# Expert rows laid out by partition, and the 53 odd rows first in the combination

## The edit

Node j*128 + p now has row p*25 + j of its half of the table, so that one partition's four tiles of a chunk are 4 KB in one piece; the index table for the scatter is computed for that order in its own tile. The chunk of 53 rows becomes the first to be loaded, combined and stored, and each of its transfers is split into one of 48 and one of 5 rows.

```diff
-        nc.gpsimd.iota(spareI[:], pattern=[[P, SLOTC]], base=(2 * NT + 1) * P, channel_multiplier=1).then_inc(iotas, 1)
+        nc.gpsimd.iota(spareI[:], pattern=[[P, SLOTC]], base=2 * NT * P + 1, channel_multiplier=1).then_inc(iotas, 1)
...
-        c.link(nc.vector.scalar_tensor_tensor(empty[:], owner[:, 1, :], 0.5, spare[:], ALU.is_lt, ALU.mult))
-        c.mark(nc.vector.scalar_tensor_tensor(second[:], row[:], -float(P), second[:], ALU.add, ALU.add))
-        c.mark(nc.vector.scalar_tensor_tensor(empty[:], row[:], -float(P), empty[:], ALU.add, ALU.add))
-        c.join()
-        nc.vector.tensor_scalar(gatherI[:], second[:], 0.0, None, ALU.max)
-        nc.vector.tensor_copy(scatterI[:], empty[:])
+        c.mark(nc.vector.scalar_tensor_tensor(empty[:], owner[:, 1, :], 0.5, spare[:], ALU.is_lt, ALU.mult))
+        c.link(nc.vector.scalar_tensor_tensor(mixed_row[:], owner[:, 0, :], float(NT), owner[:, 1, :], ALU.mult, ALU.add))
+        c.link(nc.vector.scalar_tensor_tensor(row[:], row[:], -float(P), second[:], ALU.add, ALU.add))
+        nc.vector.tensor_scalar(gatherI[:], row[:], 0.0, None, ALU.max)
+        c.mark(nc.vector.scalar_tensor_tensor(mixed_row[:], mixed_row[:], -1.0, empty[:], ALU.add, ALU.add))
+        c.link(nc.vector.tensor_scalar(second[:], second[:], -(P - 1.0) / P, None, ALU.mult))
+        c.link(nc.vector.tensor_tensor(mixed_row[:], mixed_row[:], second[:], ALU.add))
+        nc.vector.tensor_copy(scatterI[:], mixed_row[:])
...
+    order = [CHUNKS - 1, *range(CHUNKS - 1)]
+    tail = ((0, NTAIL // 16 * 16), (NTAIL // 16 * 16, NTAIL))
...
-        for m in range(CHUNKS):
+        for m in order:
             tiles = min(MC, NT - m * MC)
             for k in range(2):
-                lo = (k * NT + m * MC) * P
+                rows = io["mixed"][k * NT * P:(k + 1) * NT * P, :].rearrange("(p j) d -> p j d", p=P)
                 if tiles == MC:
-                    sp.dma_start(z[k][:, m * MC:m * MC + MC, :], io["mixed"][lo:lo + W, :].rearrange("(j p) d -> p j d", p=P)).then_inc(z_in[m], 16)
+                    sp.dma_start(z[k][:, m * MC:m * MC + MC, :], rows[:, m * MC:m * MC + MC, :]).then_inc(z_in[m], 16)
                 else:
-                    sp.dma_start(z[k][0:NTAIL, NT - 1, :], io["mixed"][lo:lo + NTAIL, :]).then_inc(z_in[m], 16)
-        for m in range(CHUNKS - 1):
-            sp.wait_ge(out_ready, m + 1)
+                    for lo, hi in tail:
+                        sp.dma_start(z[k][lo:hi, NT - 1, :], rows[lo:hi, NT - 1, :]).then_inc(z_in[m], 16)
+        sp.wait_ge(out_ready, 1)
+        for lo, hi in tail:
+            sp.dma_start(io["out"][(NT - 1) * P + lo:(NT - 1) * P + hi, :], xN[lo:hi, NT - 1, :]).then_inc(out_done, 16)
+        for n, m in enumerate(order[1:]):
+            sp.wait_ge(out_ready, n + 2)
             sp.dma_start(io["out"][m * W:m * W + W, :].rearrange("(j p) d -> p j d", p=P), xN[:, m * MC:m * MC + MC, :]).then_inc(out_done, 16)
-        sp.wait_ge(out_ready, CHUNKS)
-        sp.dma_start(io["out"][(NT - 1) * P:N, :], xN[0:NTAIL, NT - 1, :]).then_inc(out_done, 16)
-        sp.wait_ge(out_done, 16 * CHUNKS)
+        sp.wait_ge(out_done, 16 * (CHUNKS - 1 + len(tail)))
...
-        for m in range(CHUNKS):
+        for m in order:
             tiles = min(MC, NT - m * MC)
-            dve.wait_ge(z_in[m], 32)
+            dve.wait_ge(z_in[m], 32 if tiles == MC else 32 * len(tail))
```

More of the change, by code:

```diff
@@ L1340, in route_nodes @@
     row = a.sb("row", [P, SLOTC])
+    mixed_row = a.sb("mixed_row", [P, SLOTC])
     empty = a.sb("empty", [P, SLOTC])
```

## What the kernel has to compute

```python
rh = jax.nn.relu(features @ router_w1 + router_b1)
expert_logits = jax.nn.softmax(rh @ router_w2 + router_b2, axis=-1)
top_w, top_i = jax.lax.top_k(expert_logits, TOP_K)          # TOP_K = 2 of 6
routing_weights = jax.nn.softmax(top_w, axis=-1)
h1 = jax.nn.relu(jnp.einsum('bsd,edh->bseh', features, expert_w1) + expert_b1)
h2 = jax.nn.relu(jnp.einsum('bseh,ehf->bsef', h1, expert_w2) + expert_b2)
expert_out = jnp.einsum('bsef,efo->bseo', h2, expert_w3) + expert_b3
sel = jnp.take_along_axis(expert_out, top_i[:, :, :, None], axis=2)
combined = jnp.sum(sel * routing_weights[..., None], axis=2)
...
x = x + combined
```

## The kernel as it stood

| | |
|---|---|
| time, median of 3 | 1114.01 us (1113.73 to 1114.73) |
| the profiled execution | 1117.18 us, span 1115.5 us |
| DVE busy, whole span | 696.6 us (62%) |
| PE busy, whole span | 826.7 us (74%) |
| last DMA landing to expert_rows | about 1079.2 us |
| last operation of VectorE | 1105.39 us, 0.48 us long |

### One profiled run, no edit

One profiled execution on the slowest core, in us unless ns is written; L12 is line 12 of the kernel. 1 busy time (PEld: TensorE's weight loads), 2 busy tenths in 40 slices (PEclk: granted clock), 3 DMA queues, 4 the chain that ended last, 5 costly groups with the idle time before them and its releaser, 6 DMA issues. The chain is left out here.

```text
span 1115.5 us, 14868 instructions
## 1 busy us (share of the span) xinstructions
PE 826.7 (74%) x3686; PEld 533.6 (48%) x3686; DVE 696.6 (62%) x1797; ACT 507.4 (45%) x1260; POOL 559.2 (50%) x591
## 2 busy tenths in 40 slices
PE   4599448678777777877767774889968269999950
PEld 2366234344444454544434442434455158888840
DVE  7666438778788787887877878832265822222226
ACT  0233566566575665666656621121136324444410
POOL 2011577777777777777777703100000047777720
PEclk9799659988899888898998986989969579999985
DMA  5011664444344344434333300090002012333348
GB/s 172 10 48 48 155 206 111 108 109 108 108 109 110 109 108 108 110 109 109 108 108 109 108 14 1 0 313 1 0 20 99 1 54 94 93 95 95 92 126 264
DMA packets 66872, 107.35 MB, mean 96 GB/s; under 512 B 16473, under 2 KB 49262, under 8 KB 66798
## 3 DMA queue, kind: packets, MB, share of 16 engines
q0 software_dynamic: 25728, 71.99, 23.2%
q1 hardware_dynamic: 41070, 34.50, 9.8%
HBM read 88.73 MB, written 17.72 MB: 95 GB/s over the span
## 5 line engine op out<-in xcount | busy, mean ns | idle before, releaser
L600 POOL DMA_INDIRECT steps_rows<-node_table,plan_step_srcI x416 | 396.5, 953 | 135.5 <-issue 124.6
L970 PE MATMUL steps_psHome<-steps_rows,steps_hotHome 128*128 128x272 f32 x832 | 309.0, 485 | 62.8 <-DVE edges_home L756 31.2
L756 DVE TENSOR_TENSOR edges_home<-edges_home,steps_psHome 128x272 f32 x416 | 179.9, 432 | 95.1 <-PE steps_psHome L970 69.8
L970 PEld LDWEIGHTS steps_psHome<-steps_rows,steps_hotHome 128*128 128x128 f32 x832 | 154.5, 219 | 147.7 <-DVE edges_home L756 80.5
L644 ACT ACTIVATE steps_away<-plan_iota,plan_negRel 128x128 bf16<-128x128 f32 x416 | 132.0, 390 | 0.0
L835 DVE TENSOR_TENSOR steps_rows<-steps_rows,steps_psExp 128x1024 f32<-128x1024 f32 x104 | 126.2, 1214 | 0.3 <-ACT steps_psExp L671 0.3
L1759 POOL DMA_INDIRECT experts_xg<-x_rows,dense_gatherI x60 | 68.1, 1136 | 94.6 <-POOLq L1938 76.7
L679 ACT CAST steps_hotHome<-steps_hot 128x512 f32<-128x512 bf16 x104 | 64.2, 617 | 65.0 <-PE steps_psHome L970 65.0
L1766 POOL DMA_INDIRECT expert_rows<-experts_zo,dense_scatterI x60 | 59.6, 993 | 35.7 <-DVE experts_zo L1820 25.7
L251 PE MATMUL project_psQKV<-nodes_wqkv,project_xnT_ring 128*128 128x512 f32 (+1 forms) x200 | 71.2, 501 | 0.0
L1820 DVE TENSOR_TENSOR experts_zo<-experts_psE,dense_eb 128x256 f32<-128x256 f32 x60 | 25.5, 424 | 66.5 <-PE experts_psE L1876 66.5
(11 more groups left out here) (307 smaller groups left out, 1296.3 us busy)
## 6 DMA issues: line engine op xcount, KB each, us to landing
steps_rows<-node_table,plan_step_srcI POOLq DMA_INDIRECT x416, 2.8
experts_z<-expert_rows SPq DMA_DIRECT2D x12, 512.0 KB, 8.7
node_table<-project_qkv SPq DMA_DIRECT2D x25, 132.0 KB, 1.7
edges_x_rows<-node_table SPq DMA_DIRECT2D x1, 3200.0 KB
edges_x_rows<-in_x_dram SPq DMA_DIRECT2D x1, 3072.0 KB
dense_xN<-in_x_dram SPq DMA_DIRECT2D x1, 3072.0 KB
dense_ew<-in_L_ffn_expert_w_dram SPq DMA_DIRECT2D x4, 768.0 KB
x_rows<-route_x SPq DMA_DIRECT2D x6, 512.0 KB, 2.9
```

The lines of the kernel that those rows point to most:

```text
L600: pool.indirect_dma_start(rows[b % RING][:, s, 0:ROW], None, io["table"], bass.IndirectOffsetOnAxis(plan["srcI"][:, b * SB + s:b * SB + s ...
L756: nc.vector.tensor_tensor(h, h, psHome[(k * SB + s) % BANKS][:, 0:HOME], ALU.add).then_inc(home_added, 1)
L970: nc.tensor.matmul(psHome[(k * SB + s) % BANKS][:, 0:HOME], hotHome[:, s // G % 2, s % G, :], rows[k][:, s, :], start=True, stop=True).the ...
```

## On the chip

Faster: a run takes 0.5% less time than it did.

The changed kernel takes 1109.23 us (median of 5 runs, 1108.65 to 1111.38), the kernel before 1114.73 us in the runs beside it (1113.73 to 1116.26): a ratio of 0.995, 95% interval 0.9935 to 0.9964. That is 5.5 us less, where 4.0 us were forecast (1110.0 against 1114.0).

The account below looks back on a forecast made before the run. One DMA engine's tail bounds the end; without it, VectorE's combination to 1106.4 and a 512 KB store give span 1111.3; with 0.6 us index work, 3.6 us below 1115.5, perhaps tenths more. Predicted 1110.0 us, range 1107.4 to 1112.4.

Parts of the forecast that it names:

- the prediction's sum: Closing stage: combination ends at 1106.4, last store lands at 1110.8, with 0.5 us of closing the span is 1111.3.
- One engine carried the odd rows: Kernel's end: one DMA engine got all 53 rows of both odd loads and the odd store, 159 KB, 6.6 us.
- the long tail: End of the kernel before: some five 1.15 us slices at 24 GB/s; SyncE waits 7.4 us for the last store.
- the landing of one 512 KB store and the closing: After the last combination at 1106.4: store lands at 1110.8, then 0.5 us of the present closing.
- a first pair of loads: Start of closing stage: pair takes 5.9 us; less 1.5 us for one load, a single one lands in about 4.4.
- The later start: Before VectorE's first chunk: four small issues come first, 1.5 us put on the start, odd rows combined meanwhile.
- a few tenths: Expert-row loads: the 4 KB pieces may give a few tenths of a us more.
- Longer index arithmetic: Before the first gather: four extra small index-table operations, 0.22 us each and partly overlapped, add 0.6 us.
- The way to a slower end: Closing stage: issues cost 4.6 us, loads at 300 instead of 349 GB/s add 2.9 us, 1116.5 us; slower 0.04.

## Looking back

### Why the prediction was right

The main cause of the gain is that the transfers of 53 rows were split so that 48 of them spread over sixteen DMA engines. With the split alone the kernel took 1108.99 us against 1115.87 of the kernel before (ratio 0.9941, interval 0.9925 to 0.9958), as much as the whole change gained (0.995, 0.9935 to 0.9964). Split into 47 and 6 rows instead, it took 1117.47 us against 1117.97 (0.9996, 0.9985 to 1.0007), no gain.

The prediction forecast 1110.0 us, and 1109.23 were measured. Its mechanism was right; its gain, 4.0 us, was 1.5 us smaller than the measured one. Where that lies, the closing stage shows, from SyncE's first load of expert rows to the end of the span: 36.3 us before, 32.1 by the prediction's sum, 29.6 measured. The stage is taken from single executions, so its 2.5 us need not equal the 1.5 us of the medians.

- **One engine carried the odd rows.** The prediction read the five slices of 1.15 us at 24 GB/s at the end of the kernel before, a sixteenth or so of the 350 GB/s ahead of them, as one DMA engine working off 159 KB more than the others, from two loads and a store of 53 rows. This was right. In that stretch the 16 engines were busy for a share of 0.07, which is one engine, and the packets of 1 KB followed one another some 42 ns apart, where some 17 were under way at a time before. With 48 and 5 rows the slices vanish, with 47 and 6 they return, and with the 53 rows loaded first in one piece they land 7.5 us after issue instead of 2.6. The rule behind this stands in the Trainium skill, "DMA: Bandwidth & Descriptors", section "Why a DMA increments its semaphore by 16 and not by 1": the number of engines is the largest one up to 16 that divides the slowest dimension on both sides. By that rule 53 and 47 rows use one engine and 48 use sixteen, and the times of the three kernels agree. That all three odd transfers took the same engine is inferred, since the trace does not name engines: the single engine still had 127 packets of 1 KB to move from 1109.3 us on, more than the 106 that any two of the three hold.
- **What the last wait gives back.** Behind VectorE's last combination the kernel before needed 9.6 us, the changed one 3.3. The prediction had the long tail replaced by the landing of one 512 KB store and the closing, 4.9 us together. That term was 1.6 us too large. It was worked out from the landing of a first pair of loads that shared the queue; the last store had an empty queue to itself, with a slice at 1 GB/s ahead of it, which is a likely reason. Whether a store by itself lands sooner than a load was not tried.
- **The later start.** Four small loads now stand ahead of the first chunk, and the prediction put 1.5 us on VectorE's start. That is what they cost: the four issues took 1.45 us, and VectorE's start on the first chunk, counted from the first issue, went from 5.7 to 7.2 us where odd rows first was added to the split in the old layout, and from 4.9 to 6.5 us in the new one. What the prediction lacked in this place is that the new layout brings the first chunk sooner, by 0.7 to 0.8 us in the same four kernels, so that the start moved by only 0.6 us from before to after (5.9 to 6.5). It had given the layout a few tenths in all. This is nearly all of the 0.9 us by which VectorE started sooner than predicted; with the 1.6 us above it makes up the 2.5 us by which the stage was shorter.
- **Longer index arithmetic.** It was forecast to add 0.6 us before the first gather, and added 0.6 (3.06 to 3.67 us from the copy of the slot owners to the first gather).
- **The layout was worth little here.** The prediction gave the 4 KB pieces a few tenths. In the finished kernel they save 1.2 us of the closing stage (30.8 us without them, 29.6 with), less the 0.6 us of index arithmetic; the times, 1109.78 us against 1115.87 without the layout (ratio 0.9947, 0.993 to 0.9963), do not tell the two apart. With the slow engine left in place it counts for more: the layout alone took 1112.73 us against 1115.87, ratio 0.9979 (0.997 to 0.9989), perhaps since that engine too gets through its loads sooner, which no row shows. So the gains of the parts do not add up.
- **The odd rows first gave nothing.** With the split and the layout but the odd rows last, the stage was 28.7 us instead of 29.6, at times that the intervals do not tell apart (0.9944 against 0.995, each to its own runs of the kernel before). Without the split, odd rows first let the slow engine delay the first chunk instead of the last store: 1113.53 us against 1115.87, ratio 0.9979 (0.9969 to 0.9989), no better than the layout alone with the odd rows last.
- **The way to a slower end** in the prediction, 1116.5 us, was that the four issues cost 4.6 us and that rows strided by partition load at 300 GB/s and starve VectorE. The issues took 1.45 us, the loads ran faster than before, and VectorE waited for no chunk after the first. By the prediction's terms that sum counts from the forecast time (1110.4 us before the few tenths), not from the span of 1111.3 us that stands ahead of it.

The order alone, without split and layout, was not tried.

### What to carry to other kernels

A rate near a sixteenth of the full one at the end of a DMA-heavy stage is a sign to look at the row counts of its transfers: here, cutting the odd remainder of 53 into a multiple of sixteen and a small rest took the whole gain. Moving the uncut transfer to the front did not help, as it then stood ahead of the first data that was waited for. Parts of a change that act on the same wait are to be tried alone: here one of them had the whole gain, and another some 3 us that were no longer there beside the first.

### What the runs showed that was not expected

- The load rate went with the layout: 403 to 427 GB/s in pieces of 4 KB, 346 to 367 in pieces of 1 KB for the greater part of the loads. Whether the size of the pieces or the order of their addresses does it was not tried. The Trainium skill, "DMA: Bandwidth & Descriptors", section "Bandwidth", says that the HBM side, at about 358 GB/s per core, binds for such transfers, and gives that figure for both cores of a pair at work, beside 425 GB/s measured for 16 MB, issued from GpSimd, by one core alone. With one core at work the loads here passed the first figure and came up to the second.
- A load of 512 KB in 1 KB pieces kept SyncE busy for 1.1 us on average (13.69 us for twelve), in 4 KB pieces for 0.5 (5.77 us for twelve). The stores were issued sooner by it: the first 512 KB store went out 3.4 us after VectorE's first pass over the chunks began, instead of 11.3. The end hardly gained.
